# Sixteen groups instead of two in a turn of ScalarE's message loop, in a graph network with four layers on one core

### What is the reference?

```python
def _mlp(h, W, b, gamma, beta):
    h = h @ W + b
    mu = jnp.mean(h, axis=0)
    var = jnp.var(h, axis=0)
    h = (h - mu) * jax.lax.rsqrt(var + EPS) * gamma + beta
    return h * jax.nn.sigmoid(h)
...
msg = _mlp(jnp.concatenate([x[row], edge_attr], axis=1), W1, b1, g1, be1)
sums = jax.ops.segment_sum(msg, col, num_segments=N)
```

### Which lines change?

ScalarE's inner loop makes 8 turns of sixteen groups, where it made 64 turns of two. The order of groups, the slot that each uses, the semaphores and the values waited for are the same. No other engine's program is changed. `GROUPS` is 128 and `ITERS` is 64.

```diff
                 act.sem_inc(s_msg, 2)
+
                 with act.Fori(0, n_win) as w:
-                    with act.Fori(0, ITERS) as i:
-                        for h in range(2):
-                            q = 2 * (w * ITERS + i) + h
+                    with act.Fori(0, ITERS // 8) as i:
+                        for v in range(16):
+                            h = v % 2
+                            q = w * GROUPS + 16 * i + v
                             hold(act, s_mad, q + 1)
                             hold(act, p_msg.summed, q + 3)
                             S.activation(gath[:, h, :, 0:H], emsg[:, h, :, :], ACT.Silu).then_inc(s_msg, 1)
```

### What did one profiled run look like?

The page is one execution under the profiler, slowest core; times in us unless marked ns, Lnnn a source line. Parts: engine busy times, 40 slices in busy tenths (PEclk is TensorE's granted clock), DMA queues, the critical chain, the costliest instruction groups (busy, mean ns, idle before and its releaser), DMA issues.

```text
span 8114.6 us, 167112 instructions
## 1 busy us (share of the span) xinstructions
PE 5595.1 (69%) x64897; PEld 5059.4 (62%) x64897; DVE 2807.9 (35%) x5081; ACT 1285.5 (16%) x1599; POOL 3573.5 (44%) x3542
## 2 busy tenths in 40 slices
PE   6999979984444445444577635655656656999997
PEld 5999959982233333332576525555655556999996
DVE  6999821110000000000588234444444444111002
ACT  3777720000000000000244400000000000000001
POOL 2111000007777777777554067777777772000000
PEclk9999979996666666666899567777777778999996
DMA  4444418873333333333332013443434434998993
GB/s 121 186 181 182 177 62 265 257 226 82 79 83 79 83 79 83 79 83 79 92 113 88 15 38 89 109 107 99 107 99 107 114 92 142 290 291 279 291 290 90
DMA packets 522582, 1097.93 MB, mean 135 GB/s; under 512 B 150990, under 2 KB 330192, under 8 KB 509440
## 3 DMA queue, kind: packets, MB, share of 16 engines
q1 hardware_dynamic: 216192, 767.24, 29.4%
q10 hardware_dynamic: 197184, 211.90, 8.1%
q0 software_dynamic: 108896, 114.33, 7.7%
HBM read 871.53 MB, written 221.62 MB: 135 GB/s over the span
## 4 chain that ended last, share of the span: by engine, by line
POOL 34%; PE 29%; issue 16%; DVE 2%; DMA 2%; ACT 2%; POOLq 0%; DVEq 0%; ACTq 0%; SPq 0%; PEldq 0%
POOL gath L331 34%; PE banks L830 20%; PE banks L349 2%; PE banks L940 2%; DMA gath<-tab_l,idx 2%; PE banks L505 1%; PE banks L517 1%; DVE area L1715 1%; ACT gath L1300 1%; PE banks L930 1%; PE banks L497 1%; DMA gath<-counts 0%; DVE area L547 0%; ACT area L1271 0%; PE banks L1441 0%
## 5 line engine op out<-in xcount | busy, mean ns | idle before, releaser
L331 POOL DMA_INDIRECT gath<-tab_l,idx x3328 | 3147.1, 946 | 2219.8 <-DMA idx<-src_idx 1206.0
L1449 PE MATMUL banks<-area,ones 128*128 128x448 f32 (+1 forms) x1040 | 677.6, 824 | 1106.9 <-DVE area L1687 1083.9
L940 PE MATMUL banks<-oneh,gath 128*64 128x128 f32 x3328 | 670.6, 393 | 909.3 <-DMA gath<-tab_l,idx 909.3
L940 PEld LDWEIGHTS banks<-oneh,gath 128*64 128x64 f32 x3328 | 635.5, 212 | 933.4 <-DMA gath<-tab_l,idx 933.4
L1449 PEld LDWEIGHTS banks<-area,ones 128*128 128x128 f32 x1040 | 310.2, 313 | 1435.7 <-issue 1435.4
L1687 DVE TENSOR_TENSOR area<-gath,banks 128x448 f32<-128x448 f32 (+1 forms) x256 | 138.9, 584 | 1945.1 <-DMA gath<-tab_l,idx 1945.1
L790 ACT CAST wide<-banks 128x784 uint16<-128x784 f32 x784 | 651.2, 859 | 222.2 <-PE banks L747 222.1
L759 PE MATMUL banks<-feat,wide 128*128 128x129 f16 x9604 | 670.6, 220 | 0.3 <-ACT wide L790 0.3
L759 PEld LDWEIGHTS banks<-feat,wide 128*128 128x128 fp8e4 x9604 | 606.3, 97 | 0.5 <-issue 0.5
L830 PE MATMUL banks<-wide,gath 128*128 128x128 f16 x9604 | 567.7, 222 | 43.0 <-issue 22.6
L830 PEld LDWEIGHTS banks<-wide,gath 128*128 128x128 fp8e4 x9604 | 554.7, 99 | 45.8 <-issue 45.3
(11 more groups left out here) (235 smaller groups left out, 6954.7 us busy)
## 6 DMA issues: line engine op xcount, KB each, us to landing
gath<-counts SPq DMA_DIRECT2D x294, 784.0 KB, 4.4
oneh<-counts SPq DMA_DIRECT2D x294, 784.0 KB, 4.4
counts<-wide SPq DMA_DIRECT2D x98, 1568.0 KB, 5.2
gath<-counts ACTq DMA_DIRECT2D x98, 784.0 KB
area<-counts ACTq DMA_DIRECT2D x98, 784.0 KB
area<-edge_feat SPq DMA_DIRECT2D x128, 448.0 KB, 4.6
gath<-tab_l,idx POOLq DMA_INDIRECT x3328
edge_h<-area ACTq DMA_DIRECT2D x128, 416.0 KB, 5.1
```

Source lines behind the costliest of these rows:

```text
L331: pool.indirect_dma_start(out=to[:, h, c, 0:H], out_offset=None, in_=table[:, :], in_offset=bass.IndirectOffsetOnAxis(ap=idx[:, slot, c:c ...
L940: last = T.matmul(window[h][0:H, :], near[:, h, c, :], oneh[:, h, c, :], start=(c == 0), stop=(c == C - 1))
L1449: ins = T.matmul(bank[n][:, 0:(hi - lo) * H], ones[:, :], src[:, lo:hi, :].rearrange("p c f -> p (c f)"), start=first and lo == 0, stop=la ...
```

### How fast was the old version?

| what | value |
|---|---|
| time, median of three runs | 8112.19 us |
| the profiled execution's own time | 8116.56 us |
| its span, first to last instruction | 8114.6 us |
| window 3947 to 4428 us, the message pass | 481.0 us |
| VectorE busy in this window | 398.76 us |
| TensorE matmuls busy in this window | 375.33 us |
| GpSimd busy in this window | 253.45 us |
| ScalarE busy in this window | 196.92 us |
| granted TensorE clock in this window | 0.99 of full speed |

### What was expected?

The message pass's chain of waits, then VectorE's work too, was taken to bound: 7.55 us a pair less 1.28 plus 0.3 gives 6.55, saving 1.0 us for each of 56 pairs, 56 us; 8056 us, range 8040 to 8080 us.

### What happened to the run time?

Change in run time: +0.48%.

The kernel with sixteen groups in a turn takes 8152.54 us (median of 8 runs, 8148.69 to 8156.13) against 8112.47 us before (median of 8 runs beside them): the ratio is 1.0048, with a 95% interval of 1.0037 to 1.0059. It is 40 us slower. The profiled execution took 8149.36 us, its span is 8147.4 us.

A forecast was written before the change was run, and what follows sets the result against it.

The forecast's parts named there:

- the loads: ScalarE's message-pass loop: one table load per turn, so 8 instead of 64; the 56 removed are at most 71.8 us.
- The strongest rival: ScalarE's longer body: a load for each activation after a wait, time stays 8112 us; chance of within 0.2% put at 0.05.
- the load was in the chain that set the pace: Message pass: slot 0's SiLU waits for a 1.283 us load that starts after the shift, in a 7.55 us pair.
- the 0.3 us a pair for shifts that meet GpSimd: VectorE's shifts: both of a pair meet GpSimd and VectorE's loop turns show, adding 0.3 us, giving 6.55 us a pair.
- the next limit at 6.27 us a pair: Message pass without the load: chain needs 7.55 - 1.28 = 6.27 us a pair, VectorE's own work 6.23 us; both bind.

### Why was the prediction wrong?

The forecast was 8056 us, 56 us faster; measured were 8152.5 us, 40 us slower, with a ratio of 1.0048 (1.0037 to 1.0059).

**The main cause.** With 56 of the 64 activation table loads gone from ScalarE's loop, nearly every shift (VectorE's addition, line 1717) started behind a running multiply on GpSimd (line 1167) and had to wait for it: 110 of the 128 shifts took 2.24 us, where before they took 1.0 to 1.3 us. The message pass fell into a loop of SiLU, multiply, and a shift that waits for the multiply, of 4.16 us a group or 8.32 us for a pair of groups, against 7.55 us a pair with a load of 1.28 us in each. Two runs show it. Where 56 useless ScalarE operations of 1.27 us stood in place of the 56 loads, in the same loop of sixteen groups, the time was 8113.5 us. Where the row that the shift adds lay in PSUM, so that the shift had only one input in SBUF, it took 1.02 us at most beside the same multiplies, and the kernel took 8074.6 us.

**Right: the loads.** It was said that one load belongs to each turn of the loop, and that 8 would be left of 64. The trace after has 8, and a kernel with four groups in a turn had 32. The strongest rival, that each activation after a wait keeps its own load, did not happen. The Trainium skill, page "ScalarE activation tables: per-element evaluation and per-set limits", section "Table sets in the compiler and the runtime", says that the compiler's back end places the loads per block. The counts of 64, 32 and 8 agree with that, if the body of the loop is the block.

**Right: the load was in the chain that set the pace.** With the shift's row in PSUM, removing the same 56 loads did bring 8097.3 down to 8074.6 us. That is 0.4 us for each load of 1.28 us.

**Wrong: the 0.3 us a pair for shifts that meet GpSimd.** This step failed. The sum put a pair without its load at about 6.25 us, added 0.3 us because both of its shifts would meet GpSimd, and arrived at 6.55 us. It named the right meeting and priced it by the kernel before, where a shift met only the tail of a multiply: 1.32 us in the chain, 1.133 us on average. The tail was short because of the load itself, which let the second shift start first. The change took away the very thing that kept the meeting short. Without it a shift starts 0.58 us behind a multiply of 1.94 us and waits for the rest. The pair took 8.32 us and not 6.55 us; 1.77 us x 56 pairs = 99 us, and 8056 + 99 = 8155 us, within 3 us of the measured time. So with the measured pair in its place the sum gives the measured time, and nothing outside the pairs is needed.

**Wrong, and hidden behind it: the next limit at 6.27 us a pair.** This floor was the period of the chain less one load, and nearly VectorE's busy time, as if VectorE could work without a gap. With the row that the shift adds in PSUM, so that no shift waited for GpSimd, the pair took 6.9 us. A second loop closes there, one that SiLU isn't in: the products of a group (3.06 us), VectorE's add that waits for them, the shift and the one-hot matrices (1.87 us) of the next group in the same buffer slot, and that group's products. Even where no shift waited, the removed loads were worth 23 us and not 56.

**The range.** It ended at 8080 us, and the chance of a slower kernel was put at 0.01. The rows that spoke against it were in the profile before: a shift of 1.31 us that ends 0.88 us behind a multiply, and one of 1.01 us that starts before one. Two durations of one instruction with the same shapes are a question that has to be answered before a floor is built on them.

### What carries over to other kernels?

A delay on the chain may be what keeps two engines out of each other's way. Before taking it out, draw the next period without it and look at which operations now overlap, and price that overlap by a whole wait, not by the mean of the old schedule. Where one instruction has two durations, set its end against the ends of the other engines' instructions: a constant distance, as the 0.88 us here, points to a wait that is counted as busy time. An operand moved to PSUM removed the wait here, for one small copy. It turned the same unrolling from 40 us slower to 23 us faster, each against two groups in a turn with the row in the same place; both changes together were 38 us faster than the kernel before.

### What did the runs show of the hardware?

A VectorE tensor_tensor with both inputs in SBUF (128 x 832, f32) took 1.01 us alone or when it started first. Behind a running GpSimd tensor_tensor it ended 0.88 us after that one's recorded end, whether it lasted 1.23, 1.31 or 2.24 us by then: 0.878 to 0.888 us in all 334 meetings of the four kernels that had both inputs in SBUF. With one input in PSUM it took 1.00 to 1.02 us beside the same operation. GpSimd gave way too, by less, since less of the shift was left: before, the 63 multiplies that started while a shift still ran took 2.12 us on average, the other 65 took 1.94 us. With the shift's row in PSUM they took 1.95 us where they started beside a shift.

A table load in this loop took 1.283 us in every turn, although SiLU was the only function there, and SiLU followed at once: load at 4183.20, SiLU at 4184.50 us in the kernel with four groups in a turn.
